# The parity product in two halves on VectorE, and a new order of VectorE's rests

## The diff under test

From the third group on the product of `phi_q` with the two masks is made by VectorE, as one operation for each mask, around the second division; GpSimd still makes it for the first two groups. The rest of xr stands ahead of the second division, the statistics of the next group behind the rest of y, the next group's first normalisation behind the rest of the activation, and the rest of the next x ahead of the second normalisation. ScalarE rounds the next x, and copies the sums, after one chunk of the pair values instead of two. Ahead of the loop the rest of x for the third group stands before the first residual.

```diff
--- before.py
+++ after.py
@@ -359,14 +359,12 @@
             def parity_q(m):
 
                 pool.wait_ge(phi_q_ready, m + 1)
-                if m >= 2:
-                    pool.wait_ge(pe_y, 2 * (m - 1))
                 g.tensor_tensor(
                     q_par[:, m % 2].rearrange("p b g r q -> p (b g) r q"),
                     phi_q[:, :, :].rearrange("p b (g q) -> p (b g) q", q=CHUNK).unsqueeze(2)
                     .to_broadcast([P, CHUNKS * KB * TILES, 2, CHUNK]),
                     par_mask[:, :].unsqueeze(1).unsqueeze(3).to_broadcast([P, CHUNKS * KB * TILES, 2, CHUNK]),
-                    ALU.mult).then_inc(q_par_ready, 1)
+                    ALU.mult).then_inc(q_par_ready, 2)
 
             def run_state(n):
 
@@ -432,7 +430,6 @@
             pool.wait_ge(xn2_ready, TILES)
             for i in range(2, MACROS):
                 run_state(TILES * i - 1)
-                parity_q(i)
                 if i + 1 < MACROS:
                     rstd(i + 1, ve1, rstd1, ve1_ready, rstd1_ready)
                 rstd(i - 1, ve2, rstd2, ve2_ready, rstd2_ready)
@@ -642,9 +639,9 @@
             keys_by_token(1)
             round_y(0)
             copy_sums(2)
-            values_for_pairs(1, (0, 1))
+            values_for_pairs(1, (0,))
             round_x(2)
-            values_for_pairs(1, (2,))
+            values_for_pairs(1, (1, 2))
             copy_sums(3)
             values_for_pairs(1, (3,))
             keep_x2T(0)
@@ -663,11 +660,14 @@
                 values_for_state(i)
                 keys_by_token(i)
                 half_sigmoid(i - 2)
-                values_for_pairs(i, (0, 1))
-                copy_sums(TILES * i)
+                values_for_pairs(i, (0,))
                 if i + 1 < MACROS:
                     round_x(i + 1)
-                values_for_pairs(i, (2, 3) if i == LAST else (2,))
+                    copy_sums(TILES * i)
+                    values_for_pairs(i, (1, 2))
+                else:
+                    copy_sums(TILES * i)
+                    values_for_pairs(i, (1, 2, 3))
                 keep_x2T(i - 1)
                 if i < LAST:
                     values_for_pairs(i, (3,))
@@ -801,6 +801,15 @@
                 v.scalar_tensor_tensor(out=phi[:, :], in0=exp[:, :], scalar=1.0, in1=relu[:, :],
                                        op0=ALU.min, op1=ALU.add).then_inc(signal, 1)
 
+            def parity_q(m, r):
+
+                dve.wait_ge(phi_q_ready, m + 1)
+                if m >= 2:
+                    dve.wait_ge(pe_y, 2 * (m - 1))
+                v.tensor_scalar(q_par[:, m % 2, :, :, r],
+                                phi_q[:, :, :].rearrange("p b (g q) -> p b g q", q=CHUNK),
+                                par_mask[:, r:r + 1], None, ALU.mult).then_inc(q_par_ready, 1)
+
             def mask_scores(m, t):
 
                 n = TILES * m + t
@@ -1000,7 +1009,7 @@
             weights_lo((WK,))
             statistics1(1)
             sort_w_o()
-            feature_map(0, q_exp, q_relu, phi_q, q_raw_ready, (q_par_ready,), phi_q_ready)
+            feature_map(0, q_exp, q_relu, phi_q, q_raw_ready, (), phi_q_ready)
             weights_lo((WV,))
             normal1(1)
             feature_map(0, k_exp, k_relu, phi_k, k_raw_ready, (pe_ktok,), phi_k_ready)
@@ -1012,7 +1021,8 @@
             statistics1(2)
             first_pairs((2, 3))
             mask_scores(0, 1)
-            feature_map(1, q_exp, q_relu, phi_q, q_raw_ready, (q_par_ready,), phi_q_ready)
+            dve.wait_ge(q_par_ready, 2)
+            feature_map(1, q_exp, q_relu, phi_q, q_raw_ready, (), phi_q_ready)
             normalise(0, 0)
             feature_map(1, k_exp, k_relu, phi_k, k_raw_ready, (pe_ktok,), phi_k_ready)
             f_high(0)
@@ -1022,9 +1032,9 @@
             rest_y(0)
             f_low(0)
             keep_f(FV)
+            rest_x(2)
             residual1(0)
             statistics2(0)
-            rest_x(2)
             normal2(0)
             mask_scores(1, 1)
             f_high(1)
@@ -1036,27 +1046,31 @@
                     rest_xk(0)
                     f_low(1)
                 mix(i - 2, mu_r_sb, xr, xr_hi_ready, xr_ready)
-                feature_map(i, q_exp, q_relu, phi_q, q_raw_ready, (q_par_ready,), phi_q_ready)
+                if i == 2:
+                    dve.wait_ge(q_par_ready, 4)
+                feature_map(i, q_exp, q_relu, phi_q, q_raw_ready, (), phi_q_ready)
+                rest_xr(i - 2)
+                parity_q(i, 0)
                 normalise(i - 1, 1)
-                if i + 1 < MACROS:
-                    statistics1(i + 1)
-                rest_xr(i - 2)
+                parity_q(i, 1)
                 feature_map(i, k_exp, k_relu, phi_k, k_raw_ready, (pe_ktok,), phi_k_ready)
                 rest_y(i - 1)
                 if i + 1 < MACROS:
-                    normal1(i + 1)
+                    statistics1(i + 1)
                 if i == 2:
                     f_high(2)
                     f_low(2)
                 rest_act(i - 2)
+                if i + 1 < MACROS:
+                    normal1(i + 1)
                 if i >= 3:
                     residual(i - 3)
                 residual1(i - 1)
                 statistics2(i - 1)
                 mask_scores(i, 0)
-                normal2(i - 1)
                 if i + 1 < MACROS:
                     rest_x(i + 1)
+                normal2(i - 1)
                 mask_scores(i, 1)
                 gate(i - 2)
                 if i == LAST:
@@ -1204,7 +1218,7 @@
                 n = TILES * m + t
                 if t == 0:
                     pe.wait_ge(phi_k_ready, m + 1)
-                    pe.wait_ge(q_par_ready, m + 1)
+                    pe.wait_ge(q_par_ready, 2 * (m + 1))
                 if n >= 1:
                     pe.wait_ge(probs_ready, n)
                 for high in range(CHUNKS // 2):
```

## What the kernel has to compute

```python
x = x + attention(layernorm(x))     # 16 sequences of 1024 tokens, 256 features, 16 heads of 16
x = x + ffn(layernorm(x))

def attention(x):                   # causal, linear, phi(z) = elu(z) + 1, in chunks
    q, k, v = x @ W_q.T, x @ W_k.T, x @ W_v.T
    inter = phi(q) @ S_prefix       # sum of phi(k)^T v of the chunks before
    intra = (phi(q) phi(k)^T * mask) @ v
    y = (inter + intra) / clip(z_inter + z_intra, 1e-6)
    return y @ W_o.T

def ffn(x):                         # x_prev: the token before
    xr = mu_r * x + (1 - mu_r) * x_prev
    xk = mu_k * x + (1 - mu_k) * x_prev
    r = sigmoid(xr @ W_r.T)
    return r * (square(relu(xk @ W_k.T)) @ W_v.T)
```

## Baseline

| | before |
|---|---|
| median of 3 runs | 172.4 us (172.35 to 172.46) |
| the profiled execution's own time | 171.98 us |
| its span (slowest core) | 170.3 us |
| cores, shortest to longest | 169.5 to 170.3 us |
| TensorE matmul busy | 157.0 us, 92% |
| VectorE busy | 137.2 us, 81% |
| ScalarE busy | 118.9 us, 70% |
| GpSimd busy | 62.9 us, 37% |
| granted TensorE clock | 0.997 to 1.000 of full speed |

### Profiler output for the unedited kernel

One profiled execution on the slowest core, in us unless ns is written; L12 is line 12 of the kernel. 1 busy time (PEld: TensorE's weight loads), 2 busy tenths in 40 slices (PEclk: granted clock), 3 DMA queues, 4 the chain that ended last, 5 costly groups with the idle time before them and its releaser, 6 DMA issues.

```text
span 170.3 us, 7412 instructions; the slowest of 8 cores (169.5 to 170.3 us)
## 1 busy us (share of the span) xinstructions
PE 157.0 (92%) x3140; PEld 141.1 (83%) x3140; DVE 137.2 (81%) x367; ACT 118.9 (70%) x300; POOL 62.9 (37%) x76
## 2 busy tenths in 40 slices
PE   5999889978999998999899998999899999989892
PEld 5998778767898897989798997989798999878691
DVE  6589969697999769898689769798789766899853
ACT  8655946857597776977697876968687778943350
POOL 5598364432513263134514262134605250320200
PEclk9999999999999999999999999999999999999999
DMA  4882000020000000210013000300010000101011
GB/s 126 237 247 71 4 4 4 6 65 0 4 0 4 8 2 2 92 39 4 0 34 99 4 0 4 123 6 4 0 62 9 4 0 4 65 4 64 0 64 63
DMA packets 6849, 6.51 MB, mean 38 GB/s; under 512 B 928, under 2 KB 6816, under 8 KB 6816
## 3 DMA queue, kind: packets, MB, share of 16 engines
q1 hardware_dynamic: 6816, 6.03, 11.6%
HBM read 3.93 MB, written 2.10 MB: 35 GB/s over the span
## 4 chain that ended last, share of the span: by engine, by line
PE 72%; DVE 16%; issue 5%; ACT 5%; POOL 1%; POOLq 0%; DVEq 0%; ACTq 0%
PE bank L1114 18%; PE bank L1123 13%; PE bank_scores L1218 6%; PE bank_y L1123 5%; PE bank_y L1254 4%; PE bank_y L1242 4%; PE bank_kv L1197 4%; PE bank_kv L1144 3%; PE bank L1153 3%; PE bank L1285 2%; DVE stats L764 2%; PE bank L1181 2%; DVE xr_lo L905 2%; DVE yn L839 1%; PE bank L1131 1%
## 5 line engine op out<-in xcount | busy, mean ns | idle before, releaser
L521 ACT ACTIVATE v_pair<-bank 32x128 f32<-32x128 f32 x120 | 32.7, 272 | 2.7
L357 POOL TENSOR_TENSOR rstd<-ve,minus_half 128x2 f32<-128x2 f32 x15 | 12.3, 823 | 45.5 <-DVE ve L773 45.4
L364 POOL TENSOR_TENSOR q_par<-phi_q,par_mask 128x1024 f32<-128x1024 f32 x8 | 15.5, 1941 | 12.8 <-DVE phi_q L801 12.0
L514 ACT ACTIVATE v_state<-bank 32x512 f32<-32x512 f32 (+3 forms) x32 | 16.2, 580 | 2.2 <-PE bank L1123 2.1
L387 POOL TENSOR_TENSOR state<-kv_run,pair_mask 128x544 f32<-128x544 f32 x15 | 17.2, 1146 | 1.2
L383 POOL TENSOR_TENSOR kv_run<-kv_raw,kv_run 128x136 f32<-128x136 f32 x13 | 6.9, 530 | 25.9 <-ACT kv_raw L501 20.8
L1114 PE MATMUL bank<-xT_hi,w_hi 128*128 128x256 f32 x64 | 14.4, 305 | 1.4 <-DVE xT_lo L793 1.4
L1218 PE MATMUL bank_scores<-q_par,phi_k 32*32 32x64 f32 x1024 | 13.9, 222 | 0.5 <-issue 0.5
L1218 PEld LDWEIGHTS bank_scores<-q_par,phi_k 32*32 32x32 f32 x1024 | 11.2, 103 | 2.8 <-issue 1.0
L1114 PE MATMUL bank<-xT_hi,w_lo 128*128 128x256 f32 x64 | 12.8, 281 | 0.0
L1114 PE MATMUL bank<-xT_lo,w_hi 128*128 128x256 f32 x64 | 12.7, 280 | 0.0
(11 more groups left out here) (195 smaller groups left out, 448.1 us busy)
## 6 DMA issues: line engine op xcount, KB each, us to landing
x_sb<-in_L_attn_x_dram SPq DMA_DIRECT2D x8, 256.0 KB, 3.8
out_dram<-out_sb SPq DMA_DIRECT2D x7, 256.0 KB, 2.2
w_nat<-in_L_attn_W_q_dram SPq DMA_DIRECT2D x1, 256.0 KB, 3.8
w_nat<-in_L_attn_W_k_dram SPq DMA_DIRECT2D x1, 256.0 KB, 6.1
w_nat<-in_L_attn_W_v_dram SPq DMA_DIRECT2D x1, 256.0 KB, 7.2
w_nat<-in_L_attn_W_o_dram SPq DMA_DIRECT2D x1, 256.0 KB, 7.6
w_nat<-in_L_ffn_W_r_dram SPq DMA_DIRECT2D x1, 256.0 KB, 7.8
w_nat<-in_L_ffn_W_k_dram SPq DMA_DIRECT2D x1, 256.0 KB, 8.0
```

The lines of the kernel that those rows point to most:

```text
L357: g.tensor_tensor(out[:, :], ve[:, :], minus_half[:, :], ALU.pow).then_inc(signal, 1)
L364: g.tensor_tensor(q_par[:, m % 2].rearrange("p b g r q -> p (b g) r q"), phi_q[:, :, :].rearrange("p b (g q) -> p (b g) q", q=CHUNK).unsqu ...
L514: a.activation(v_state[rows, m % 2, :, c, :, 0:DH], heads[rows], ACT.Copy).then_inc(v_ready, 1)
L521: a.activation(v_pair[key_rows(slot, c), m % 2, c].rearrange("p t b r s w -> p (t b) r s w")[:, :, :, slot, 0:DH], pairs[c * CHUNK:(c + 1) ...
```

## Measured

The kernel now needs 3.1% more time.

| | before | after |
|---|---|---|
| median | 172.43 us | 177.99 us (176.80 to 178.38) |
| ratio, 95% interval | | 1.031 (1.026 to 1.036) |
| the profiled execution's own time | 171.98 us | 178.38 us |
| its span (slowest core) | 170.3 us | 176.7 us |
| its cores, shortest to longest | 169.5 to 170.3 us | 173.0 to 176.7 us |

The changed kernel is 3.1% slower, where 171.8 us and at most 173.0 us had been forecast. First the page of the changed kernel (header, busy times, and the granted clock in 40 slices of 4.4 us), then two of its cores (span and mean granted clock).

What follows compares the result with a forecast made beforehand. The prediction took TensorE to be busy in nearly all of each 18.97 us steady group. It summed 172.4 - 1.2 (steady groups) + 0.6 (start and third group) = 171.8 us, last group neutral, range 170.8 to 173.0.

Steps and rivals of the forecast that it cites:

- the stall of 0.7 us before the gate's products: TensorE's one real stall per steady group, awaiting xr's rest; its 0.71 us goes in four groups, 2.9 us at most.
- the two parity halves: On VectorE, about 0.68 us each: the first fits y's 0.5 us slack, the second falls into the wait for y's rounding.
- the way to a slower kernel that the forecast held strongest: Strided halves of about 1 us exceed the slack: each group loses 0.2, about 173.5 us; chance of slower 0.22.
- the second normalisation end 10.3 us behind the attention: Steady groups: x2's turn now starts 10.6 us behind the attention; about 0.3 us stays, 4 x 0.3 = 1.2 us won.
- ready 0.7 us before TensorE turns x2, as slack: Steady groups: the second normalisation's 0.7 us lead, of which VectorE's longer chain leaves about 0.3 us.
- the start win 0.7 us by the early rest of x: Ahead of the loop, x's rest before the residual wins back a 1.3 us wait; 0.7 reaches VectorE's chain.
- the third group lose 1.25 us by the two operations ahead of its second division: No VectorE idle time there, so xr's rest and first half push y's turn by 1.25 us: 0.6 lost.

## Review

### Why the prediction was wrong

The forecast was 171.8 us, the measured time 177.99 us. The main cause of the loss is that the next group's statistics, with the wait for GpSimd's inverse root behind them, moved onto the chain on VectorE that ends before TensorE turns x2. With the statistics alone back behind the second division, the changed kernel took 170.46 us; with the parity product back on GpSimd instead, it still took 177.22 us.

In what follows the steady groups are the fourth to the seventh. The turn of x2 is TensorE's transposition of the second normalisation's result, once a group, and a group's length goes from one such turn to the next. The attention is TensorE's products of the second tile, which the second division waits for. Rests are the subtractions on VectorE that give the low half of an operand, and single rows are those of core 3.

1. The forecast let the stall of 0.7 us before the gate's products go. Right. xr's rest took the idle time in front of the second division, and the gate's products no longer wait. That the gain is real shows with the statistics back: a group takes 18.23 us there, 0.73 us less than before the change.

2. The forecast gave the two parity halves, the product of `phi_q` with one mask each, no price in a steady group. Right, and they are shorter than forecast: 0.48 us and not 0.68 us. The first delayed the second division by 0.05 us or less in a steady group, the second lay in the wait for y's rounding. So the way to a slower kernel that the forecast held strongest, halves of 1 us each, was not taken; the kernel is slower for another reason.

3. The forecast had the second normalisation end 10.3 us behind the attention, where TensorE turned x2 10.6 us behind it, so that each steady group wins 0.3 us. This is the step that failed. The attention ended at 84.14 us, the second normalisation at 95.16 us, 11.02 us behind it, and the turn started at 95.21 us, 11.07 us behind it: 0.5 us a group lost instead of 0.3 us won. The operations themselves add up to 10.24 us, near the forecast; the other 0.78 us are two waits between them. VectorE stood idle for 0.59 us for GpSimd's inverse root of the next group's normalisation, which took 1.08 us (from 88.79 us) behind the moved statistics. And the first residual, which waits for the signal of the last residual just before it, lost 0.19 us. With the last residual moved into the first of these waits, both were gone, a group took 18.65 us, and the kernel 171.99 us. That is near the forecast's 18.67 us for a group (18.97 - 0.3).

4. The forecast read that x2's normalised form is ready 0.7 us before TensorE turns x2, as slack. The number was right and the reading wrong. The turn also waits for x's rest, because it writes the same bank, and before the change x's rest (92.10 to 92.78 us) ended only 0.15 us before the turn at 92.93 us. What the turn waits for was ready 10.45 us behind the attention before the change and 11.02 us after it, and of these 0.57 us only the 0.1 us of real slack stayed hidden. Nor did x's rest ahead of the second normalisation make the chain longer: with their order turned round the kernel took 180.58 us, since the turn then waited for x's rest, behind a wait of 0.20 us for the second root.

```profile
91.45 0.74 DVE L870 TENSOR_SCALAR xn<-x,mv,rstd 128x256 f32<-128x256 f32 x2 [0.20 <-POOL rstd L357]
92.10 0.68 DVE L793 TENSOR_TENSOR xT_lo<-bank,xT_hi 128x512 fp32r<-128x512 f32 x1
```

These are the two rows of VectorE before the change: the first in isolation looks like slack, and the second takes it away.

5. The forecast had the start win 0.7 us by the early rest of x, and the third group lose 1.25 us by the two operations ahead of its second division: 0.6 us lost together. That was near. Counted from the turn of the third group's normalised x, just ahead of what the change moved, the first turn of x2 came 0.55 us earlier on every core, and the second 0.8 us later. Of the early start 0.23 us were left behind the shift for the feed-forward part, which took 0.98 us beside a GpSimd operation instead of 0.69 us. With the old order of the two operations in the third group alone, that group took 17.6 us instead of 18.3 us and the fourth 19.44 us instead of 19.7 us, 1.0 us back. The fourth group's part of this, 0.25 us, the forecast did not have.

6. The clock was not in the forecast at all, and it made about 2 us of the loss of 5.6 us. Before, TensorE's one stall a group was 0.71 us and the clock stayed at 2.4 GHz; after, it idled for 1.08 us and, 0.85 us of scores later, for 0.39 us, and in four executions 14 of 32 cores fell to 1.2 GHz once or twice, 1.5 us each time. As the slowest core sets the time, each of the four paid for one or two drops. With both stalls filled by matmuls that compute nothing, none of 24 cores fell, and the time was 176.10 us.

In sum, on core 1 with its clock up and counted from the turn of the third group's x: 0.8 us up to the second turn of x2, 0.5 us in each of four steady groups (2.0 us), 0.25 us more in the fourth and 0.1 us behind them are about 3.1 us. (The 3.6 us by which this core's span is longer, 173.1 against 169.5 us, hold 0.5 us from ahead of that event, where the cores of the kernel before differ by 0.8 us among themselves.) Of the 5.6 us between the medians that leaves about 2.5 us, in the main the clock's on the slowest core. Filling the stalls gave back 1.9 us of it, with a last stretch that was 0.4 to 0.8 us longer on seven cores for a reason that stays open. The new order of ScalarE's work, and the early rest of x ahead of the loop, were not tried alone; the 0.55 us of the latter are read from the turns.

### What to carry to other kernels

Before an operation is moved into or behind a wait, follow the whole chain that then ends last, with its round trips to other engines: an operation that feeds a short one on another engine, whose result comes back, costs its own time and the round trip too, unless something independent stands between them. Slack is the smallest gap over all that an operation waits for, buffers that come free included; the instruction's own wait list tells them, a single row of the trace doesn't. And a stall of TensorE that grows from 0.7 to 1.1 us can cost more than its length, on some cores only, so compare cores whose clock stayed up first and price the drops by themselves.

### What the runs showed of the hardware

The same 128x2 operation on GpSimd, the inverse root, took 1.08, 0.88 or 0.69 us, each beside another operation of VectorE. These are GpSimd's rows of the changed kernel (core 3), then one with the statistics back (core 3):

```profile
88.79 1.08 POOL L357 TENSOR_TENSOR rstd<-ve,minus_half 128x2 f32<-128x2 f32 x1 [7.01 <-DVE ve L773]
93.39 0.69 POOL L357 TENSOR_TENSOR rstd<-ve,minus_half 128x2 f32<-128x2 f32 x1 [3.52 <-DVE ve L773]
```

```profile
84.76 0.88 POOL L357 TENSOR_TENSOR rstd<-ve,minus_half 128x2 f32<-128x2 f32 x1 [4.56 <-DVE ve L773]
```

The first ran beside the activation's rest, a subtraction of two operands that both lie in SBUF; the second beside the mask, which has its large operand in PSUM; the third beside a parity half, with one large operand in SBUF, and it took 0.88 us. The first and the third ended alike, 0.56 us behind the end of the VectorE operation beside them (89.31 us, and 85.08 us with the statistics back), as though GpSimd had begun only then. The Trainium skill, in "GPSIMD Engine Reference" (section "Specifications"), says that GpSimd shares its SBUF interfaces with VectorE and contends with VectorE instructions that have two SBUF inputs or run in a 2-port performance mode. The first two rows agree with that. The third would need the parity half to run in such a mode; its 0.48 us for 512 elements, where the feature map takes 0.68 us for as many, fits that, as its end does, but neither shows it.

It works the other way round as well, and costs more. With the parity product back on GpSimd (1.89 us from 101.44 us on), xr's rest began at 101.51 us and took 2.38 us instead of 0.69 us: it ended at 103.89 us, 0.56 us behind GpSimd's end. In the other steady groups on that core (5) xr's rest began first, took 0.69 us, and GpSimd's product took 2.4 us. The shift of x2 in the changed kernel did the same on a smaller scale. VectorE's row, and GpSimd's (core 3):

```profile
39.14 0.98 DVE L886 TENSOR_TENSOR shift<-x2T 128x512 f32<-128x512 f32 x1 [0.54 <-ACT x2T L540]
```

```profile
38.29 1.29 POOL L385 TENSOR_TENSOR state<-kv_run,pair_mask 128x544 f32<-128x544 f32 x1
```

GpSimd ended at 39.58 us, and the shift at 40.12 us, 0.54 us later; before the change the shift started at 39.42 us, with GpSimd already done (39.33 us), and took 0.69 us. Both times VectorE ends as though it had moved its data only from GpSimd's end on. The Trainium skill, in "SBUF — State Buffer" (section "SBUF: two separate sides"), calls the shared pair an exclusive lock: who starts first keeps it for the whole instruction, and the other is blocked. These meetings agree with that, in both orders.
